# Causal mask of a latent attention: added in PSUM by VectorE instead of by mask products

**Profile.** One profiled execution on the slowest core, in us unless ns is written; L12 is line 12 of the kernel. 1 busy time (PEld: TensorE's weight loads), 2 busy tenths in 40 slices (PEclk: granted clock), 3 DMA queues, 4 the chain that ended last, 5 costly groups with the idle time before them and its releaser, 6 DMA issues. The chain is left out here.

```text
span 1845.3 us, 25067 instructions
## 1 busy us (share of the span) xinstructions
PE 1559.2 (84%) x8906; PEld 934.5 (51%) x8906; DVE 1119.5 (61%) x2032; ACT 820.1 (44%) x1415; POOL 262.8 (14%) x235
## 2 busy tenths in 40 slices
PE   3687874999999999999999998868999996249991
PEld 2445443554446454465445553355666765227670
DVE  4554465668775787757976578757767675301114
ACT  1454442454553445534454354414666663113332
POOL 3100000211121211212111121110000000332220
PEclk9998886999999999999999999977999998569995
DMA  4100002000100001000000000033000004322214
GB/s 117 46 1 1 1 1 60 1 13 13 29 13 6 13 13 35 12 7 7 13 13 13 7 12 7 18 113 65 1 1 2 1 1 143 128 79 64 63 59 147
DMA packets 63256, 61.77 MB, mean 33 GB/s; under 512 B 20544, under 2 KB 54336, under 8 KB 62880
## 3 DMA queue, kind: packets, MB, share of 16 engines
q1 hardware_dynamic: 59728, 50.83, 9.5%
q0 software_dynamic: 3408, 9.34, 1.4%
HBM read 41.21 MB, written 18.81 MB: 33 GB/s over the span
## 5 line engine op out<-in xcount | busy, mean ns | idle before, releaser
L1073 DVE TENSOR_SCALAR xa_ex<-xa_ex 128x1024 f32<-128x1024 f32 x256 | 183.2, 716 | 179.0 <-ACT xa_ex L960 177.6
L960 ACT ACTIVATE xa_ex<-xa_p_s 128x1024 f32<-128x1024 f32 x256 | 261.1, 1023 | 46.1 <-PE xa_p_s L818 45.9
L818 PE MATMUL xa_p_s<-xa_qT,xa_kT 64*128 64x512 f32 x1024 | 256.5, 618 | 10.2 <-ACT xa_kT L915 5.7
L829 PE MATMUL xa_p_o<-xa_ex,xa_kv 128*64 128x512 f32 x1024 | 250.6, 607 | 13.1 <-DVE xa_ex L1073 13.1
L1082 DVE TENSOR_TENSOR xa_acc<-xa_acc,xa_ex 128x1024 f32<-128x1024 f32 x192 | 256.2, 1334 | 6.6
L908 ACT ACTIVATE xa_kv<-xa_p_bg 128x512 f32<-128x512 f32 x128 | 77.1, 603 | 231.8 <-PE xa_p_bg L768 231.8
L757 POOL TENSOR_TENSOR xa_kv<-xa_t 128x256 f32<-128x256 f32 x64 | 67.3, 1052 | 725.3 <-DVE xa_t L989 725.3
L829 PEld LDWEIGHTS xa_p_o<-xa_ex,xa_kv 128*64 128x64 f32 x1024 | 61.4, 136 | 186.0 <-issue 149.0
L818 PEld LDWEIGHTS xa_p_s<-xa_qT,xa_kT 64*128 64x128 f32 x1024 | 87.3, 186 | 118.0 <-issue 61.1
L1467 ACT ACTIVATE la_prob<-la_p_s,la_nmx 128x512 f32<-128x512 f32 (+3 forms) x256 | 117.8, 534 | 29.8 <-DVE la_nmx L1559 29.8
L1559 DVE TENSOR_REDUCE la_nmx<-la_p_s 128x2 f32<-128x1024 f32 (+3 forms) x128 | 102.3, 820 | 33.7 <-PE la_p_s L1383 32.7
(11 more groups left out here) (293 smaller groups left out, 2596.0 us busy)
## 6 DMA issues: line engine op xcount, KB each, us to landing
xa_rcp<-xa_inverse_rows SPq DMA_DIRECT2D x62, 128.0 KB, 2.8
rows<-la_blank SPq DMA_DIRECT2D x39, 129.0 KB, 5.1
me_xt<-rows SPq DMA_DIRECT2D x39, 129.0 KB, 2.1
xw_cx<-in_ctx SPq DMA_DIRECT2D x4, 1024.0 KB, 5.6
me_w1s<-in_L_ffn_w SPq DMA_DIRECT2D x8, 512.0 KB, 10.2
me_w2s<-in_L_ffn_w SPq DMA_DIRECT2D x8, 512.0 KB, 9.7
me_w1s<-routed SPq DMA_DIRECT2D x8, 512.0 KB, 7.8
xw_cx<-in_L_xattn_Wkv SPq DMA_DIRECT2D x4, 512.0 KB, 5.3
```

Of the source, the lines that this page charges most:

```text
L818: last = nc.tensor.matmul(p_s[:, u % 2, j, :], kT[rows, p % 2, c * P:(c + 1) * P], qT[rows, p % 2, :], start=True, stop=True)
L829: last = nc.tensor.matmul(p_o[j * XD:(j + 1) * XD, :], kv[:, p % 2, c, P + j * XD:P + (j + 1) * XD], ex[:, u % 4, j, :], start=(c == 0), s ...
L960: nc.scalar.activation(ex[:, u % 4, :, :], p_s[:, u % 2, :, :], ACT.Exp, scale=XD ** -0.5).then_inc(m["exp_ready"], 1)
L1073: nc.vector.tensor_scalar(e, e, LO, HI, ALU.max, ALU.min).then_inc(m["clipped"], 1)
```

**Timings so far.**

| what | value |
|---|---|
| time, median of 3 runs | 1846.98 us (1843.57 to 1848.58) |
| profiled execution: its own time / its span | 1847.04 us / 1845.3 us |
| TensorE products busy in the span | 1559.2 us (84%) |
| VectorE busy | 1119.5 us (61%) |
| ScalarE busy | 820.1 us (44%) |
| GpSimd busy | 262.8 us (14%) |
| first and last score products of the latent attention start | 1244.5 us, 1532.2 us |

**Computes.**

```python
def _mla(h, Wq, Wdkv, Wuk, Wuv, Wo):
    q = (h @ Wq).reshape(B, S, HEADS, hd)
    c = h @ Wdkv
    k = (c @ Wuk).reshape(B, S, HEADS, hd)
    v = (c @ Wuv).reshape(B, S, HEADS, hd)
    scores = jnp.einsum('bqhd,bkhd->bhqk', q, k) / jnp.sqrt(jnp.asarray(hd, h.dtype))
    causal = jnp.tril(jnp.ones((S, S), bool))
    scores = jnp.where(causal, scores, jnp.asarray(-1000000000.0, h.dtype))
    a = jax.nn.softmax(scores, axis=-1)
    out = jnp.einsum('bhqk,bkhd->bqhd', a, v).reshape(B, S, D)
    return out @ Wo
```

**Patch.** The mask becomes a float32 tile, the identity in bf16 goes, and the mask products go with it. VectorE adds the mask, for both heads at once, to each diagonal tile in PSUM before it takes the maximum. The second half of the turned probabilities of unit 1 is copied out of PSUM by ScalarE instead of VectorE. GpSimd prepares one tile fewer, and VectorE waits once for GpSimd's tiles.

```diff
-        ident_b = sc.sb("ident_b", [P, P], BF16)
-        mask_b = sc.sb("mask_b", [P, P], BF16)
+        mask = sc.sb("mask", [P, P])
...
         def scalar_takes(x):
             f = x[1]
             if f[0] == "P":
-                return (f[1] % LN, f[2]) in ((0, 0), (1, 0))
+                return (f[1] % LN, f[2]) in ((0, 0), (1, 0), (1, 1))
             return f[0] in ("V", "O")
...
-            nc.gpsimd.memset(mask_b[:, :], 0.0).then_inc(m["pool_steps"], 1)
-            nc.gpsimd.memset(ident_b[:, :], 0.0).then_inc(m["pool_steps"], 1)
-            pool.wait_ge(m["pool_steps"], UP + 4)
-            nc.gpsimd.affine_select(out=mask_b[:, :], in_=mask_b[:, :], compare_op=ALU.is_ge, fill=MASKED, base=0,
-                                    pattern=[[-1, P]], channel_multiplier=1).then_inc(m["pool_steps"], 1)
-            nc.gpsimd.affine_select(out=ident_b[:, :], in_=ident_b[:, :], compare_op=ALU.not_equal, fill=1.0, base=0,
+            nc.gpsimd.memset(mask[:, :], 0.0).then_inc(m["pool_steps"], 1)
+            pool.wait_ge(m["pool_steps"], UP + 3)
+            nc.gpsimd.affine_select(out=mask[:, :], in_=mask[:, :], compare_op=ALU.is_ge, fill=MASKED, base=0,
                                     pattern=[[-1, P]], channel_multiplier=1).then_inc(m["pool_steps"], 1)
...
-                            nc.tensor.matmul(p_s[:, g % 2, hh, c0:c0 + nk], q[rows, b % 2, group // 2, i * P:(i + 1) * P],
-                                             k[rows, b % 2, group, 0:nk], start=(j == 0 and (i, c0) == LU[n][0]), stop=False)
-                for i, c0 in LU[n]:
-                    c1 = c0 + i * P
-                    for hh in range(2):
-                        last = nc.tensor.matmul(p_s[:, g % 2, hh, c1:c1 + P], ident_b[:, :], mask_b[:, :], start=False, stop=((i, c0) == LU[n][-1]))
+                            last = nc.tensor.matmul(p_s[:, g % 2, hh, c0:c0 + nk], q[rows, b % 2, group // 2, i * P:(i + 1) * P],
+                                             k[rows, b % 2, group, 0:nk], start=(j == 0 and (i, c0) == LU[n][0]),
+                                             stop=(j == 2 and (i, c0) == LU[n][-1]))
                 last.then_inc(m["s_full"], 1)
...
             def maxima(g):
                 n = g % LN
                 dve.wait_ge(m["s_full"], UP + g + 1)
+                for i, c0 in LU[n]:
+                    c1 = c0 + i * P
+                    diagonal = p_s[:, g % 2, :, c1:c1 + P]
+                    last = nc.vector.tensor_tensor(diagonal, diagonal, mask[:, :].unsqueeze(1).broadcast_to([P, 2, P]), ALU.add)
+                ch.step(last)
                 for t, (i, c0) in enumerate(LU[n]):
                     last = nc.vector.tensor_reduce(nmx[:, g % 4, t, :], p_s[:, g % 2, :, c0:c0 + (i + 1) * P], AX.X, ALU.max, negate=True)
                 last.then_inc(m["max_ready"], 1)
...
+            dve.wait_ge(m["pool_steps"], UP + POOL_STEPS)
             maxima(0)
```

More of the change, by code:

```diff
@@ L1305, in _ @@
             nc.gpsimd.memset(blank[:, :], 0.0).then_inc(m["blank_ready"], 1)
-        POOL_STEPS = 13
+        POOL_STEPS = 11
         @block.tensor
```

**Forecast.** TensorE was taken to pace the latent attention; of 21 us freed by removing mask products, about half, 10 us, should arrive, since VectorE, at 89%, does not fit in every unit: 1837 us predicted, range 1824 to 1849 us.

**After the run.** The edit hardly moved the run time (-0.46%).

The median fell from 1846.98 us (1843.57 to 1851.41, 9 runs) to 1839.14 us (1834.90 to 1841.96, 9 runs). The ratio is 0.9954 with a 95% interval of 0.9945 to 0.9963: 7.8 us by the medians, where 10 us were forecast. The profiled execution took 1834.9 us, with a span of 1833.1 us.

What follows compares the result with a forecast made beforehand.

Steps and rivals of the forecast that it cites:

- TensorE sets the pace there.: Latent attention, about 290 us of span: TensorE sets the pace, busy 49.41 of a typical 50 us, VectorE 35.03.
- The products are worth 21 us.: Removing 256 mask products from TensorE in the latent attention's 96 score units frees 20 to 27 us, taken as 21.
- The adds cost VectorE 54 us, net 36 us.: Latent attention: 128 in-place adds cost VectorE 54 us; with 96 turnarounds and 22 us of copies removed, net 36 us.
- About half should arrive, since VectorE fits on average but not in every unit.: Of 21 us, 10 arrive: VectorE reaches 89% in latent attention, too full in units where next-batch projections are split.
- The strongest way to the other side,: Latent attention: late exponential delays next scores' bank, 0.1 us net lost per unit, 10 us slower, 1857 us; slower chance 0.17.
- the moved copy: In the latent attention, 32 copies of 689 ns, 22 us, leave VectorE for ScalarE, where there is room.

**Why the prediction was right.**

**What caused the 7.8 us.** The mask products held TensorE, which paced most of the latent attention. From its first to its last score products (the stage, below) it took 287.7 us before. With neither mask products nor adds it took 269.7 us, and the kernel 1828.98 us (ratio 0.9902, 0.9879 to 0.9925): 18.0 us were freed. The adds on VectorE gave 8.0 us of that back, so with the change the stage takes 277.7 us. In the profiled execution 2.3 us more went at the stage's end, 1.7 us of them in products that ran in part at TensorE's lower clock; that leaves 7.7 us, beside 7.8 us by the medians. That the other executions divide in the same way is not shown.

**"TensorE sets the pace there."** Right in the main. Moving 21 us of copies from VectorE to ScalarE, with the mask products kept, changed nothing that can be measured (ratio 0.9988, 0.9972 to 1.0005; stage 287.4 us), while taking products from TensorE did. But in the third unit of batches 2 and 3, where the rows of the next batch are scaled and turned as well, VectorE was the full engine before the change already: busy 4.39 of 4.46 us, TensorE 3.50 us.

**"The products are worth 21 us."** A little high: 18.0 us. With no mask most units of batches 2 and 3 got 0.18 to 0.33 us shorter, about the time from two or four mask products to the next product (0.22 and 0.33 us in the middle). But some did not get shorter at all, such as the ninth and the fifteenth of a batch (2.22 us before, after, and with no mask). The mask products do not set the time there; ScalarE was busy 2.11 of the 2.22 us, but that it is the limit was not tried. The forecast counted all 96 units.

**"The adds cost VectorE 54 us, net 36 us."** High. Each add took 423 ns in the middle (422 to 433), as taken from a multiply of the same size. But two adds in a row took 0.76 us, not 0.85 us, and a copy that finds its data ready starts some 0.08 us before the maximum ahead of it has ended. VectorE's busy time in the stage was 227.0 us with adds and 179.6 us without: 47.4 us. With 21 us of copies gone, it rose by 24.7 us from the kernel before. The Trainium skill, "VectorE: DVE Perf Modes", section "The TRN2 errata — SBUF-src ops pay a fixed extra latency per instruction", gives (N + 151) / 0.96 ns for a float32 add of two tensors, as measured at 512 and 2048 elements; for 256 elements that is an estimate of 424 ns. The trace agrees (423 ns), here with one operand and the output in PSUM.

**"About half should arrive, since VectorE fits on average but not in every unit."** Right, but partly by luck. That it was half came from no calculation: 18.0 us freed less 8.0 us given back leave the 10 us that 21 less 11 were to leave, with both terms about 3 us too high. The reason named, units with projections of the next batch, holds for the larger share. Batches 1 to 3 gave back 1.6 us each, 4.9 us in all. VectorE's average rose only to 82%, but in the third unit of batches 2 and 3 it was busy 5.11 of 5.21 us, and that unit took 5.21 us instead of 3.95 us without adds. With equally many adds put behind the maximum, on spare tiles, the one batch with projections beside it that ran at an undisturbed clock throughout took 70.84 us, against 70.72 us with the adds in place and 69.08 us with none: the time in VectorE's queue is the cost there. The other 3.1 us were given back in the last batch, which has no projections beside it; this the forecast did not foresee. There the longer way from scores to exponential cost about as much as the queue (59.98 us in place, 58.26 us set aside, 56.90 us with none).

**The strongest way to the other side,** 0.1 us lost in each unit because the scores wait for their bank, came only in small part. In the whole stage such waits grew from 2.8 us to 6.1 us by TensorE's own waits (in the last batch from 1.0 to 2.5 us), and from 7.5 us to 13.6 us by those of its weight loads.

**What the forecast left out.** It counted the moved copy as 22 us off VectorE and did not say what the adds would be worth without it. With the copy left on VectorE and the adds kept, the kernel took 1845.31 us (ratio 0.9983, 0.9964 to 1.0001), so by the medians most of the gain was gone. By the profiled execution of that kernel the extra queueing itself is small (0.7, 0.2 and 0.0 us in three of four batches); in the remaining batch the granted clock fell from 1.00 to a mean of 0.65 over 7 us behind a row of waits of TensorE, and that batch took 74.0 us, after 70.9 us for the one ahead of it. The other executions were not profiled, but their mean granted clock points the same way: 0.921 in the middle, 0.925 in the changed kernel, and the one execution at 0.926 took 1836.17 us. Why the clock fell there is open.

**What to carry to other kernels.**

Where one engine is full, work moved off it pays by its start-to-start time, but what arrives is decided where the taking engine is locally full, not by its average: look for the unit with the most other work in it, and reckon there what the new work will cost. The trace of the kernel before shows it already: VectorE at 70% on average, and busy 4.39 of 4.46 us in one unit. Moving a second piece of work away from the taking engine can be worth nothing by itself (1846.09 us for the copy alone) and still matter together with the first move (1845.31 us without it, 1839.14 us with it), so both are judged together.

**What the runs showed of the hardware.**

TensorE's clock can fall in the middle of a dense stage. In two of the kernels tried, the one with the copy left on VectorE and the one with the adds on spare tiles, the granted clock went from 1.00 to 0.50, 2.4 to 1.2 GHz, at or right after a unit in which TensorE waited several times; where equally many adds were done on spare tiles behind the maximum, it had been busy 3.49 of 5.31 us there. The batch concerned took 3.1 and 6.1 us longer than an undisturbed one of the same execution. The same unit in other batches, and in the changed kernel with 3.49 of 5.21 us busy, left the clock at 1.00, so this does not settle when it falls. The Trainium skill, "TensorE: Matmul & The Clock Gate", section "A second HAM failure mode: psum-queue depth-cycling", describes a kernel whose clock swings because TensorE idles briefly and often between groups of products. In the two traces the fall does come behind such idling (waits of 0.3 to 1.0 us), but the changed kernel's like idling left the clock at 1.00, so they do not confirm it as the cause.

A drop of the same kind at the stage's end (16 output products in 5.37 us instead of 3.69 us) showed in the changed kernel and in three of the four others, also with the copy moved alone (5.38 us), where TensorE's work is that of the kernel before; with no mask it did not come (3.69 us). It is not put down to the change.
